# Softmax denominators returned through two copies in DRAM: four transfers in place of sixteen, in an attention kernel

**Profile.** How to read it: one execution, slowest core, us unless ns; L and a number is a source line. 1 busy time by engine, 2 the same in 40 slices (tenths; PEclk the granted TensorE clock), 3 DMA queues, 4 the chain that set the end, 5 groups by cost and what they waited for, 6 DMA issues and landing times. The chain is left out here.

```text
span 1345.8 us, 32573 instructions
## 1 busy us (share of the span) xinstructions
PE 1167.6 (87%) x11883; PEld 549.4 (41%) x11883; DVE 975.9 (73%) x1122; ACT 822.4 (61%) x1007; POOL 639.2 (47%) x993
## 2 busy tenths in 40 slices
PE   5999999999998996998789689698968969988853
PEld 3565656555543332333333234233323423333321
DVE  6666666677776895978679578678857858886624
ACT  4545454554436775777567568577757857776751
POOL 6666565665642312554435345345534435544432
PEclk9999999999998998999889799889989989998987
DMA  9655454676424232324333252423424424241241
GB/s 263 187 157 168 143 152 151 172 200 167 120 103 102 73 104 68 98 73 126 71 103 105 60 137 73 112 78 96 115 72 111 115 68 114 74 129 54 72 120 52
DMA packets 179420, 153.34 MB, mean 114 GB/s; under 512 B 62553, under 2 KB 155225, under 8 KB 179281
## 3 DMA queue, kind: packets, MB, share of 16 engines
q1 hardware_dynamic: 179280, 151.45, 40.9%
HBM read 81.25 MB, written 51.35 MB: 99 GB/s over the span
## 5 line engine op out<-in xcount | busy, mean ns | idle before, releaser
L836 DVE TENSOR_REDUCE mxp<-ps 128x2 f32<-128x1024 f32 (+2 forms) x576 | 682.3, 1217 | 202.8 <-PE ps L820 110.2
L1368 ACT ACTIVATE pr<-ps 128x1024 f32<-128x1024 f32 x576 | 577.2, 1023 | 282.3 <-PE ps L1435 274.4
L1457 PE MATMUL ps<-pr,vt 128*32 128x256 f32 (+2 forms) x5304 | 361.4, 370 | 6.4 <-issue 2.7
L1435 PE MATMUL ps<-qs,ks 50*128 50x512 f16 (+3 forms) x1536 | 233.3, 338 | 50.2 <-DMA qs<-mp 29.0
L1190 POOL TENSOR_SCALAR_AFFINE_SELECT pr<-pr 128x256 f32<-128x256 f32 (+1 forms) x448 | 192.3, 449 | 106.8 <-ACT pr L1368 106.0
L814 PE MATMUL ps<-ks,qs 48*128 48x512 f16 (+2 forms) x1792 | 231.0, 311 | 6.4 <-DVE mxp L836 1.5
L1457 PEld LDWEIGHTS ps<-pr,vt 128*32 128x32 f32 x5304 | 122.3, 110 | 154.0 <-issue 126.1
L1435 PEld LDWEIGHTS ps<-qs,ks 50*128 50x128 f16 x1536 | 69.9, 94 | 236.1 <-issue 225.8
L692 PE MATMUL ps<-xTh,wguT 128*128 128x512 f16 x384 | 145.8, 380 | 0.0
L692 PE MATMUL ps<-xTl,wguT 128*128 128x512 f16 x384 | 145.5, 379 | 0.0
L1467 PE MATMUL ps<-woT,aT 128*128 128x256 f16 x384 | 59.9, 300 | 97.0 <-POOL aT L1205 80.4
(11 more groups left out here) (94 smaller groups left out, 1143.4 us busy)
## 6 DMA issues: line engine op xcount, KB each, us to landing
v_d<-vs SPq DMA_DIRECT2D x16, 1024.0 KB, 5.3
vt<-v_d SPq DMA_DIRECT2D x32, 512.0 KB, 5.2
xs<-in_L_attn_x SPq DMA_DIRECT2D x16, 512.0 KB, 4.5
q_parts_d<-parts SPq DMA_DIRECT2D x16, 512.0 KB, 3.0
k_parts_d<-parts SPq DMA_DIRECT2D x16, 512.0 KB, 3.1
gate_d<-gs SPq DMA_DIRECT2D x16, 512.0 KB, 3.2
qs<-q_parts_d SPq DMA_DIRECT2D x64, 128.0 KB, 3.2
ks<-k_parts_d SPq DMA_DIRECT2D x64, 128.0 KB, 3.1
```

What stands on the lines that cost most here:

```text
L836: dve.tensor_reduce(dst, ps[:, slot:slot + 2, :].rearrange("p t (n s) -> p (t n) s", s=w), axis=AX.X, op=ALU.max).then_inc(keep["max_dve"] ...
L1368: act.activation(probs(step, s).rearrange("p (t j) s -> p t j s", t=2)[:, :, hs[0]:hs[-1] + 1, 0:w], ps[:, slot:slot + 2, 0:w * len(hs)].r ...
L1435: ins = pe.matmul(ps[:, slot + t, o:o + w], ks[g][r, j, kb * P:(kb + 1) * P], qs[g][r, j, lo:lo + w], start=o == 0, stop=True, skip_group_ ...
L1457: ins = pe.matmul(ps[VW * j:VW * (j + 1), O0, o:o + w], vt[g % 2][:, kb, j, :], probs(step, s)[:, j, at:at + w], start=first and part != 1 ...
```

**Old kernel.**

| | before |
|---|---|
| time, three runs (us) | 1355.72, 1359.86, 1364.6 (median 1359.86) |
| profiled execution (us) | 1347.56, span 1345.8 |
| granted TensorE clock, mean | 0.945 |
| TensorE busy (us) | 1167.6 (87%) |
| VectorE busy (us) | 975.9 (73%) |
| ScalarE busy (us) | 822.4 (61%) |
| GpSimd busy (us) | 639.2 (47%) |
| 512 KB transfers, issue to landing, medians (us) | 3.0 to 5.3 |
| instructions | 32573 |

**Computes.**

```python
def attention(xn, wq, wk, wv, wo):                      # xn: (8, 1024, 256), h = 16, dk = 16
    Q, K = (apply_rope(split_heads(xn @ w.T), sin, cos) for w in (wq, wk))
    V = split_heads(xn @ wv.T)
    scores = einsum('bhqd,bhkd->bhqk', Q, K) / sqrt(dk)
    scores = where(causal, scores, -inf)
    attn = einsum('bhqk,bhkd->bhqd', softmax(scores), V)
    return merge_heads(attn) @ wo.T

xn = layernorm(x, axis=-1)
h = silu(xn @ (w_gate / 127).T) * (xn @ (w_up / 127).T)
g = silu(h @ (w_down / 127).T)
out = x + attention(xn, wq, wk, wv, wo) * g
```

**Modification.** The inverted sums take another way back. They are stored to `inv_d` by one transfer, copied within DRAM to `sums_d` by one transfer that repeats each head's row 16 times, and loaded from there to `sc` by two transfers of 128 partitions; before, 16 transfers (12 for the last sequence) loaded 16 partitions each. All of it stands in one function, right behind the wait for the inverse, in the group of the inverse; the loads stood in the next group before, behind the loads of the stacks of q and k and the moves of the rows. The sums' move to `raw_d` goes first among the moves and has its own semaphore. The loads of the stacks are issued behind the moves and the load of v.

The order of turns, the turns of the products with v, and the places of the copies, inverses, scalings and projections in a group change. In the last group the second half's sums are fetched and returned at its start, four tiles are split and projected after all products, ScalarE issues the last sums' moves, and the final tiles' operations are dealt out anew among VectorE, ScalarE and GpSimd.

```diff
-        raw_d, sums_d = (nc.dram_tensor(n, [B, HALVES, H, CH], F32).ap() for n in ("raw_d", "sums_d"))
+        raw_d = nc.dram_tensor("raw_d", [B, HALVES, H, CH], F32).ap()
+        inv_d = nc.dram_tensor("inv_d", [B, HALVES, H, CH], F32).ap()
+        sums_d = nc.dram_tensor("sums_d", [B, HALVES, H, DK, CH], F32).ap()
...
-        ORDER = "EMEEMEMEMEMEMEMEMEMEMEMEMEMEMEMEMMEM"
+        ORDER = "EMEMEMEMEMEMEMEMMEMEMEMEMEMEMEMEEMEM"
...
-            V_AT = (10, 13, 13, 20, 26, 30, 32, 35, TURNS + 2, TURNS + 4)
-            V_HALF_AT = (10, 15, 15, 23, 28, 32, 35, TURNS + 1, TURNS + 5, TURNS + 7)
+            V_AT = (8, 13, 13, 18, 24, 28, 34, TURNS + 1, TURNS + 1, TURNS + 3)
+            V_HALF_AT = (8, 15, 15, 20, 26, 31, 34, TURNS + 3, TURNS + 5, TURNS + 5)
...
-            TAKE1, TAKE0, MAXT, NEG, SPLIT_AT = 4, 9, 26, 12, 12
-            INVERT, HALVE, ADD = 16, (0, 5), (4, 15)
-            WO, MUL = (8, 18), (5, 10)
+            TAKE1, TAKE0, MAXT, NEG, SPLIT_AT = 2, 7, 25, 12, 11
+            INVERT, HALVE, ADD = 15, (1, 10), (12, 12)
+            WO, MUL = (11, 22), (5, 10)
...
-            WO_LAST = (3, 5, 7, 13, 15, 16, 17)
+            WO_LAST = (3, 5, 7, NU, NU, NU, NU)
...
-                def load_sums(b, c):
-                    if b > 1:
-                        sp.wait_ge(t_norm.sem, t_norm.after((b - 2, (c + 1) * CT - 1)))
-                    sp.wait_ge(o_sst[c], (b + 1) * 16)
-                    for h in range(sum_rows(b) // 8):
-                        r = h * DK % P
-                        sp.dma_start(sc[b % 2][r:r + DK, h * DK // P, c * CH:(c + 1) * CH],
-                                     sums_d[b, c, h:h + 1].to_broadcast([DK, CH])).then_inc(o_sld[c], 16)
+                def return_sums(b, c):
+
+                    sp.wait_ge(o_inv[c], b + 1)
+                    sp.dma_start(inv_d[b, c].rearrange("h (i e) -> (h i) e", i=8), sums[c][:, :]).then_inc(o_sst[c], 16)
+                    sp.wait_ge(o_sst[c], (b + 1) * 16)
+                    sp.dma_start(sums_d[b, c], inv_d[b, c].unsqueeze(1).to_broadcast([H, DK, CH])).then_inc(o_copied[c], 16)
+                    if b > 1:
+                        sp.wait_ge(t_norm.sem, t_norm.after((b - 2, (c + 1) * CT - 1)))
+                    sp.wait_ge(o_copied[c], (b + 1) * 16)
+                    for kd in range(KD):
+                        n = P // DK
+                        sp.dma_start(sc[b % 2][:, kd, c * CH:(c + 1) * CH],
+                                     sums_d[b, c, kd * n:(kd + 1) * n].rearrange("h r q -> (h r) q")).then_inc(o_sld[c], 16)
 
                 def group(step, prev):
                     b, g = step
+                    if prev:
+                        move_output(nth(step, -1), 1)
+                    if step == LAST:
+                        fetch_sums(B - 1, 1)
+                        return_sums(B - 1, 1)
+                    if prev:
+                        if ahead(step, 1):
+                            sp.wait_ge(pv_pe.sem, pv_pe.after(nth(step, -1)))
+                            load_v(nth(step, 1))
                     if ahead(step, 3):
                         sp.wait_ge(st_pe.sem, st_pe.after(earlier(step, 1)))
                         load_stacks(sp, keep, parts_d, nth(step, 3))
-                    if prev:
-                        move_output(nth(step, -1), 1)
-                        if ahead(step, 1):
-                            sp.wait_ge(pv_pe.sem, pv_pe.after(nth(step, -1)))
-                            load_v(nth(step, 1))
-                        if sums_of(nth(step, -1)):
-                            load_sums(*sums_of(nth(step, -1)))
...
                     if sums_of(step):
-                        store_sums(*sums_of(step))
+                        return_sums(*sums_of(step))
...
                 over_groups(group, group)
                 store_output(B - 2, 1)
                 load_output(B - 1, 1)
-                fetch_sums(B - 1, 1)
-                store_sums(B - 1, 1)
-                load_sums(B - 1, 1)
                 move_output(LAST, 1)
...
+                for j in range(GH):
+                    r, o = P - GH * DK + j * DK, j * VW
+                    act.dma_start(sc[(B - 1) % 2][r:r + DK, KD - 1, CH:2 * CH], ot[o + DK:o + VW, 1]).then_inc(o_last, 16)
...
```

More of the change, by code:

```diff
@@ L912, in attention_phase @@
         sums = [sb(f"sums{c}", [P, CH // 8], F32) for c in range(HALVES)]
-        raw_d, sums_d = (nc.dram_tensor(n, [B, HALVES, H, CH], F32).ap() for n in ("raw_d", "sums_d"))
+        raw_d = nc.dram_tensor("raw_d", [B, HALVES, H, CH], F32).ap()
+        inv_d = nc.dram_tensor("inv_d", [B, HALVES, H, CH], F32).ap()
+        sums_d = nc.dram_tensor("sums_d", [B, HALVES, H, DK, CH], F32).ap()
+        o_copied = [sem(f"o_copied{c}") for c in range(HALVES)]
+        o_last = sem("o_last")
+        o_row = [sem(f"o_row{c}") for c in range(HALVES)]
         o_raw = [sem(f"o_raw{c}") for c in range(HALVES)]
@@ L1045, in half_pieces @@
                 return out
-            TAKE1, TAKE0, MAXT, NEG, SPLIT_AT = 4, 9, 26, 12, 12
-            INVERT, HALVE, ADD = 16, (0, 5), (4, 15)
-            WO, MUL = (8, 18), (5, 10)
-            V_BEFORE, V_LAST = (0, 0, 1, 1, 2, 2), (3, 5, 7, 10, 11, 12, 14, 16, NU, NU)
-            WO_LAST = (3, 5, 7, 13, 15, 16, 17)
+            TAKE1, TAKE0, MAXT, NEG, SPLIT_AT = 2, 7, 25, 12, 11
+            INVERT, HALVE, ADD = 15, (1, 10), (12, 12)
+            WO, MUL = (11, 22), (5, 10)
+            V_BEFORE, V_LAST = (0, 0, 1, 1, 2, 2), (4, 5, 7, 10, 11, 12, 14, 16, NU, NU)
+            WO_LAST = (3, 5, 7, NU, NU, NU, NU)
             TAKE1_LAST, TAKE0_LAST = 3, 8
-            HALVE_LAST = (0, 1, 3, 11, 12, 13, 14)
+            HALVE_LAST = (0, 1, 3, NU, NU, NU, NU)
             def landed(step, c):
                 b, g = step
-                return o_in[b % 2][c], (b // 2 * NG + g) * (GH + 1) * 16 + (2 * GH if step == LAST else GH + 1) * 16
+                return o_in[b % 2][c], (b // 2 * NG + g + (2 if (step, c) == (LAST, 0) else 1)) * GH * 16
             def sums_of(step):
@@ L1107, in move_output @@
                     sp.wait_ge(o_act.sem, o_act.after(step, c + 1))
+                    if (step, c) == (LAST, 0):
+                        sp.wait_ge(o_sld[c], B * KD * 16)
+                    if step != LAST:
+                        sp.dma_start(raw_d[b, c, g * GH:(g + 1) * GH], ot[DK:P:VW, c]).then_inc(o_row[c], 16)
                     for j in range(GH):
                         r, o = g % 2 * GH * DK + j * DK, j * VW
-                        sp.dma_start(oc[b % 2][r:r + DK, g // 2, c * CH:(c + 1) * CH], ot[o:o + DK, c]).then_inc(o_in[b % 2][c], 16)
@@ L1111, in move_output @@
[L1111 to L1114, removed]
+                        rows = slice(r, r + DK)
+                        sp.dma_start(oc[b % 2][rows, g // 2, c * CH:(c + 1) * CH], ot[o:o + DK, c]).then_inc(o_in[b % 2][c], 16)
@@ L1116, in fetch_sums @@
+                        if step == LAST and c == 0:
+                            sp.dma_start(sc[b % 2][rows, g // 2, c * CH:(c + 1) * CH], ot[o + DK:o + VW, c]).then_inc(o_in[b % 2][c], 16)
                 def fetch_sums(b, c):
                     n = sum_rows(b)
-                    sp.wait_ge(*landed((b, n // 8 // GH - 1), c))
+                    sp.wait_ge(o_row[c], (b * NG + n // 8 // GH) * 16)
                     sp.dma_start(sums[c][0:n, :], raw_d[b, c, 0:n // 8].rearrange("h (i e) -> (h i) e", i=8)).then_inc(o_raw[c], 16)
-                def store_sums(b, c):
-                    n = sum_rows(b)
+                def return_sums(b, c):
@@ L1123, in store_sums @@
                     sp.wait_ge(o_inv[c], b + 1)
-                    sp.dma_start(sums_d[b, c, 0:n // 8].rearrange("h (i e) -> (h i) e", i=8), sums[c][0:n, :]).then_inc(o_sst[c], 16)
-                def load_sums(b, c):
+                    sp.dma_start(inv_d[b, c].rearrange("h (i e) -> (h i) e", i=8), sums[c][:, :]).then_inc(o_sst[c], 16)
+                    sp.wait_ge(o_sst[c], (b + 1) * 16)
+                    sp.dma_start(sums_d[b, c], inv_d[b, c].unsqueeze(1).to_broadcast([H, DK, CH])).then_inc(o_copied[c], 16)
@@ L1195, in scale_tile, with low_part @@
                     pool.wait_ge(*landed((b, NG - 1), t // CT))
-                    pool.wait_ge(o_sld[t // CT], (b * H + sum_rows(b) // 8) * 16)
+                    pool.wait_ge(o_sld[t // CT], (b + 1) * KD * 16)
                     pool.tensor_tensor(columns(oc, tile), columns(oc, tile), columns(sc, tile), ALU.mult).then_inc(t_norm.sem, 1)
+                def low_part(tile):
+                    pool.wait_ge(t_hi.sem, t_hi.after(tile))
+                    hi, lo = aT[:, tile[1] % TILES, 0], aT[:, tile[1] % TILES, 1]
+                    pool.tensor_tensor(lo, columns(oc, tile), hi, ALU.subtract).then_inc(t_lo.sem, 1)
                 def split_tile(tile):
@@ L1201, in split_tile @@
                     pool.wait_ge(t_wo.sem, t_wo.after(earlier(tile, TILES)))
[L1202 to L1205, removed]
```

(53 more changed lines are left out.)

**Outcome.** New time over old: 0.9161, so faster.

The kernel after takes 1245.34 us (median of four runs, 1240.76 to 1251.83), the kernel before beside it 1359.74 us: a ratio of 0.9161, 95% interval 0.911 to 0.9212.

What follows compares the result with a forecast made beforehand. The prediction took TensorE to set the pace in the attention phase, held up about once per sequence by the late return of the inverted sums. Gains of 62 + 8 + 10 = 80 us gave 1280 us, range 1256 to 1312.

Steps and rivals of the forecast that it cites:

- The wait, 62 us forecast: Attention phase, seven sequences: GpSimd's 73 us idle for the inverted sums nearly all goes, 62 us net of new waits.
- The queue, 8 us forecast: Transfer queue, freer by 12 issues each time, should save some 8 of the 29.0 us of waits for the maxima.
- The strongest objection of the prediction: Blocked queue delays moves and maxima's loads 6 to 8 us in 16 returns; TensorE awaits exponentials: about 1385 us; slower 0.03.
- The end, 10 us forecast: End of kernel: last moves no longer held by second half's sums, TensorE's 16.6 us wait shrinks: about 10 us.
- The other reason that was given: End of kernel: second half's sums no longer hold the last moves from 1316.45 to about 1324 us.

**Why the prediction had the direction right and the size too small.**

The prediction said 80 us of gain: 62 us from the wait of GpSimd for the inverted sums, 8 us from a freer transfer queue, 10 us at the end. The measured gain is 114 us, 1359.74 to 1245.34 us. The mechanism was right; one term, the queue, was mis-sized by 46 us, and two parts of the change, worth 23 us and minus 38 us, were left out of the sum. The loss hid most of the mis-sized term, so that the sum came as near as it did is partly luck: with the stack loads left in front the change would have gained 150 us (1206.94 against 1356.52).

**The main cause.** The inverted sums now come back through four transfers, issued as soon as the inverse is there, instead of sixteen issued in the next group behind the eight loads of the stacks of q and k (the stack loads), five moves and the load of v. With this return alone the kernel before took 1238.78 us instead of 1355.08, 116 us less. TensorE waited for GpSimd 80.4 us before, 11.2 us with the return alone and 4.3 us after the whole change.

**The wait, 62 us forecast: right.** With GpSimd's wait taken away and all transfers left as they were, the kernel took 1293.19 us, 62 us less. TensorE's wait for GpSimd fell from 80.4 to 10.5 us there, and its waits for the maxima, which come through the same transfer queue, rose from 29.0 to 43.2 us, which ate part of the gain. The forecast had allowed for new waits but not for where they would come, so an agreement to the microsecond is not to be read as more.

**The queue, 8 us forecast: the step that failed.** It was worth 54 us, the difference between the kernel without the wait (1293.19 us) and the kernel with the new return (1238.78 us). The prediction took the 29.0 us of waits for the maxima as the whole prize and about a quarter of it as reachable. It should have asked what sixteen issues do once the kernel runs faster: the maxima's waits were 43.2 us there and 8.9 us with four transfers. Of the 54 us, 29.6 us are TensorE's idle time and 24.2 us its busy time, for the same matmuls, at a mean clock of 0.952 and 0.982.

**The place took the wait away, the number freed the queue.** Four transfers of which the copy and the loads stood at the old place, in the next group, gained 15 us and left GpSimd's wait at 73.5 us. Sixteen loads at the new place, straight from the stored inverses, left TensorE's wait for GpSimd at 4.5 us, but its waits for the maxima were 23.4 us instead of 2.8, and they cost 38 us against the four transfers beside them (1246.92 against 1208.49 us, both with the stack loads in front; 1283.05 against 1245.34 in the kernel after). If this step is the same in the kernel with the return alone, some 38 of the 54 us are the number of issues, an estimate. What else is in the 54 us, that the issues no longer stand between the two moves of the next group and that the row of sums goes first under a semaphore of its own, was not tried apart. The prediction priced the place rightly and the number too low. The Trainium skill, "DMA: Bandwidth & Descriptors", section "Issuing engines are not separate DMA queues", calls the sequencer's time to initiate a transfer "usually small relative to the DMA itself". For one transfer that agrees loosely here: an issue took a median of 0.42 us, and such a load landed in a median of 1.9 us. Sixteen issues in a row took 8.37 us in the sequence looked at, more than four such landings.

**The clock was not in the sum.** Stalls of 73.8 us, put ahead of one scaling in each of seven sequences of a kernel that had no such waits there, cost 90.0 us, 1.22 us for each microsecond. A forecast that adds up wait rows alone is low by that much where the waits are of this kind.

**Two parts had no price.** The new order of turns gives 23 us on top of the return, and 28 us when it alone is taken out of the whole change (1273.14 us). The stack loads behind the moves lose 38 us: put back in front, the kernel took 1206.94 us. They hold the queue while a half's row of sums is ready to go; in the sequence looked at the row goes 4.2 us late, the fetch waits for it, and the maxima or the inverse behind the fetch hold TensorE up. Moved further back, behind the maxima, they cost nothing (1204.85 us). The strongest objection of the prediction, a queue that delays moves and maxima while the new turns make TensorE wait for exponentials, was thus real in its first half, but its cause was this part and not the new return's own waits, and it was smaller than the gain. The waits of the scores for exponentials rose only from 2.0 to 8.8 us.

**The end, 10 us forecast: right in size.** The last group's order alone gave 10.9 us (1219.38 to 1208.49 us), and TensorE's wait for VectorE at the last tiles is 15.2 us with the old order and 4.6 us with the new one, as forecast. The other reason that was given, that the second half's sums no longer hold the last moves, came half true: in the kernel after they hold the last moves of the first half instead. Which piece of the new order gives the 10.9 us was not tried apart.

Together: 116 for the return, 23 for the turns, 11 for the last group, less 38 for the stack loads, is 112 of the 114 us. These steps lead one by one from the kernel before to the kernel after, so that they add up is no test of them. The times stand beside different runs of the kernel before, with medians from 1351 to 1357 us, so a few microseconds of agreement are not to be read as more.

What stays open: how the 54 us divide among single waits of the queue and between the number of issues, their place and the row that goes first, and whether sixteen loads at the new place alone would help the kernel before, which was not tried.

**What to carry to other kernels.**

An in-order transfer queue is priced by what stands behind each entry: ask for every issue, and every wait of the queue, which ready transfer it holds back, and move bulk loads that nobody needs soon to a place where the queue would stand idle. Removing a wait speeds up everything around it, so price what else goes through the queue at the new pace, and count a wait of TensorE with the slow matmuls behind it. When a change has several parts, run each alone: here one part lost 38 us inside a change that gained 114.

**What the runs showed of the hardware that was not expected.**

A wait of 2.86 us was followed by six microseconds at a granted clock of 0.50 (the lower level, 1.2 GHz), in which TensorE was busy 5.53 us. The same pair of matmuls took 0.39 us ahead of the wait and 0.61 us behind it; by that ratio, an estimate, the 5.53 us would have been some 3.5 us at the full clock, so this wait for the maxima cost nearly 5 us and not 2.86. The stack loads landed in medians of 4.8 and 5.3 us when they were issued behind a 512 KB load of v and in 3.2 and 3.1 us in the kernel before, where they went ahead of it; in the kernel that has them behind the maxima they landed in 3.0 us. Whether the longer way by itself cost time was not tried apart.
